# Self-attention with a third unit turned by squares through DRAM, smaller and earlier weight loads, and projections in two steps

### Which function is being tuned?

```python
def _attn(xq, xc, Wq, Wk, Wv, Wo, bo):
    q, k, v = (xq @ Wq), (xc @ Wk), (xc @ Wv)      # split into 16 heads of 64
    attn = softmax(einsum('bnhd,bshd->bhns', q, k) * 64 ** -0.5)
    return einsum('bhns,bshd->bnhd', attn, v).reshape(B, N, 1024) @ Wo + bo

for L in range(2):
    x = _attn(ln(x, g1, b1), ln(x, g1, b1), Wq1, Wk1, Wv1, Wo1, bo1) + x
    x = _attn(ln(x, g2, b2), context, Wq2, Wk2, Wv2, Wo2, bo2) + x
    h, gate = split(ln(x, g3, b3) @ Wp + bp)
    x = (h * gelu(gate)) @ Wf + bf + x
```

### What does the change do?

Self-attention turns units 0 to 2 by squares and only unit 3 by TensorE; cross-attention keeps two and two. The two tiles that held the turned units become one, and the DRAM buffer gets a third part. The projection of all batches but the last is done in two steps, half a row sum in each, in self-attention as well as in cross-attention. The rows of the second group of self-attention are normed at the group's first step, and those of the third and fourth groups have their moments one step and their norm one step sooner; some weight products move by a step. The loads of the feed-forward weights, of the next layer's value weights and of its query and key weights are cut into four, four and eight pieces and begun at other steps: the query and key weights from step 44 of the layer, as the feed-forward weights' splits allow, where they were at steps 52 to 57. At the kernel's start ScalarE's queue loads the parameters and the second half of the first query and key weights. At the boundary of the layers one step does its weight products after the feed-forward residuals.

```diff
 HG = 4
 UPB = HEADS // HG
-BY_SQUARES = 2
-BY_PE = UPB - BY_SQUARES
+BY_SQUARES = (3, 2)
+LATE = (0, 0)
...
-SELF_W_AT = {1: (0, 0, 2, 1, 1, 2, 1, 1), 2: (0, 0, 3, 1, 1, 1, 1, 1), 3: (0, 0, 3, 1, 1, 2, 0, 1)}
-CROSS_W_AT = (2 * [-7] + 3 * [-6] + 2 * [-4] + 3 * [-3] + 2 * [-2] + 2 * [-1] + 2 * [1],
+SELF_W_AT = {1: (0, 0, 2, 1, 1, 1, 2, 1), 2: (0, 0, 3, 1, 2, 1, 1, 0), 3: (0, 0, 3, 1, 2, 1, 0, 1)}
+CROSS_W_AT = ([-7] + 4 * [-6] + [-4] + 3 * [-3] + 3 * [-2] + 2 * [-1] + 2 * [1],
               [2, 2, 4, 5, 5, 6, 6, 7, 9, 9, 10, 10, 12, 13, 14, 17])
 PERIOD = max(FF_Y_AT)
...
                 self.put(base - 2 + a // 2, ("w", L, 0, 0, a))
             for g in range(1, SELF.groups):
-                if (L, g) == (0, 1):
-
-                    self.rows(base, L, 0, g, moments=-6, norm=-2)
+                if g == 1:
+
+                    self.rows(base, L, 0, g, moments=-2 if L else -3, norm=0, early=True)
                 else:
-                    self.rows(base + (g - 1) * U, L, 0, g)
+                    self.rows(base + (g - 1) * U, L, 0, g, moments=-3, norm=-2)
...
+def late(n, b):
+
+    return LATE[n] if b < B - 1 else 0
+
+
 def in_two_steps(n, b):
 
-    return n == 1 and b < B - 1
+    return b < B - 1
+
+
+def weighed_at(S):
+
+    for lag in (PV_LAG, PV_LAG + 1):
+        unit = unit_at(S - lag)
+        if unit and unit[3] == UPB - 1 and lag == PV_LAG + late(*unit[1:3]):
+            return unit
+    return None
+
+
+def projected_at(S):
+
+    for lag in (Y_LAG, Y_LAG + 1, Y_LAG + 2):
+        unit = unit_at(S - lag)
+        if unit and unit[3] == UPB - 1:
+            L, n, b, q, k = unit
+            step = lag - Y_LAG - late(n, b)
+            if step == 0:
+                return unit, (0,) if in_two_steps(n, b) else (0, 1)
+            if step == 1 and in_two_steps(n, b):
+                return unit, (1,)
+    return None, ()
...
-              UNITS + 8: [("wv", 1, 0, 0)], UNITS + 10: [("wv", 1, 0, 1)],
+              UNITS + 18: [("wv", 1, 0, 0)], UNITS + 20: [("wv", 1, 0, 1)],
               PERIOD + 10: [("wv", 1, 1, 0)], PERIOD + 12: [("wv", 1, 1, 1)]}
     for L in range(LAYERS):
...
-        pt = sb("pt", [P, BY_PE, HG * P])
         sq = sb("sq", [P, SQ_RING, SQUARES, HG * SQUARE])
-        pt_sq = sb("pt_sq", [P, BY_SQUARES, SQUARES, HG * SQUARE])
+        pt_sq = sb("pt_sq", [P, UPB * SQUARES, HG * SQUARE])
+        pt = pt_sq[:].rearrange("p (u i) x -> p u (i x)", u=UPB)
         ot = sb("ot", [P, 2, CHUNKS // 2, P])
...
             load_x(0)
             load_raw(0, 0, 0)
-            sp.dma_start(par_sb[:], par).then_inc(par_in, 16)
-            load_raw(0, 0, 1)
             load_x(1)
...
             def store_squares(L, n, b, q, k):
 
-                squares, m = PHASES[n].squares, squares_no(k)
+                squares, m, ab = PHASES[n].squares, squares_no(k), att_batch(L, n, b)
                 sp.wait_ge(squares_turned, m + 1)
-                if k >= UPB:
-                    sp.wait_ge(moved[q], moved_by(k // UPB - 1))
-                sp.dma_start(turns[q, :, 0:squares], sq[:, m % SQ_RING, 0:squares]).then_inc(stored[q], 16)
-
-            def fetch_squares(L, n, b, q, k):
-
-                squares, j_rows = PHASES[n].squares, PHASES[n].J
-                sp.wait_ge(stored[q], 16 * (k // UPB + 1))
-                if k >= UPB:
-                    sp.wait_ge(pv, 2 * att_batch(L, n, b))
+                if ab:
+                    sp.wait_ge(moved[q], moved_by(q, ab - 1))
+                sp.dma_start(turns[q * P:(q + 1) * P, 0:squares], sq[:, m % SQ_RING, 0:squares]).then_inc(stored[q], 16)
+
+            def fetch_squares(L, n, b, q):
+
+                squares, j_rows, ab = PHASES[n].squares, PHASES[n].J, att_batch(L, n, b)
+                sp.wait_ge(stored[q], 16 * stores(q, ab))
+                if ab:
+                    sp.wait_ge(pv, 2 * (ab - 1) + q // 2 + 1)
                 for j in range(squares):
                     rows = min(SQUARE, (j_rows - j * SQUARE + 15) // 16 * 16)
-                    sp.dma_start(pt_sq[j * SQUARE:j * SQUARE + rows, q],
-                                 turns[q, :, j].rearrange("(i c) x -> c i x", i=SQUARES)[0:rows]).then_inc(moved[q], 16)
-
-            RAW_PARTS_AT = (UNITS + 20, UNITS + 21, UNITS + 24, UNITS + 25)
+                    sp.dma_start(pt_sq[j * SQUARE:j * SQUARE + rows, q * SQUARES:(q + 1) * SQUARES],
+                                 turns[q * P:(q + 1) * P, j].rearrange("(i c) x -> c i x", c=SQUARE)[0:rows]).then_inc(moved[q], 16)
+
...
-                    if T in (28, 29):
-                        if T == 28:
-                            sp.wait_ge(item_made, done("p", L, 1, 1, 1))
-                        load_w1_part(L, T - 28)
-                    if T == 32 and L + 1 < LAYERS:
+                    if T in W1_PARTS_AT:
+                        sp.wait_ge(item_made, done("p", L, 1, 1, 1))
+                        load_w1_part(L, W1_PARTS_AT.index(T))
+                    if T in WV_PARTS_AT and L + 1 < LAYERS:
                         splits_done(("wv", L, 1, 1))
-                        load_wv(L + 1, 0)
+                        load_wv_part(L + 1, 0, WV_PARTS_AT.index(T))
+                    if T in RAW_PARTS_AT and L + 1 < LAYERS:
+                        half, part = RAW_PARTS[RAW_PARTS_AT.index(T)]
+                        if half == 0:
+                            splits_done(("f1", L, 0, 1))
+                        load_raw_part(L + 1, 0, half, part, 4)
                     if T == LAYER_UNITS and L + 1 < LAYERS:
...
                 unit = unit_at(S - SQUARES_LAG)
-                if unit and unit[3] < BY_SQUARES:
+                if unit and by_squares(unit[4]):
                     L, n, b, q, k = unit
                     store_squares(*unit)
                     if q:
-                        fetch_squares(L, n, b, q - 1, k - 1)
-                    if q == BY_SQUARES - 1:
-                        fetch_squares(*unit)
+                        fetch_squares(L, n, b, q - 1)
+                    if q == BY_SQUARES[n] - 1:
+                        fetch_squares(L, n, b, q)
             STORES = (FG, B - 2, B)
             start = 0
...
+                    if BY_SQUARES[n] < 2 * half + 2:
+                        pe.wait_ge(pt_s, turned_by_pe(k - UPB + 2 * half + 2))
                     for h in range(half * HEADS // 2, (half + 1) * HEADS // 2):
                         u, t, col = h // HG, h % HG, h % (HEADS // 2) // 2 * P
-                        turned_h = pt_sq[0:J, u, :, t * SQUARE:(t + 1) * SQUARE] if u < BY_SQUARES else pt[0:J, u - BY_SQUARES, t * P:(t + 1) * P]
+                        if u < BY_SQUARES[n]:
+                            turned_h = pt_sq[0:J, u * SQUARES:(u + 1) * SQUARES, t * SQUARE:(t + 1) * SQUARE]
+                        else:
+                            turned_h = pt[0:J, u, t * P:(t + 1) * P]
                         ins = nc.tensor.matmul(ot_ps[half][DH * (h % 2):DH * (h % 2) + DH, col:col + P],
...
-                unit = unit_at(S - Y_LAG)
+                if weighed_at(S):
+                    weigh_values(*weighed_at(S))
                 L, ff_rows = ff_batches_at(S, FF_Y_AT)
-                if unit and unit[3] == UPB - 1 and not closing:
-                    project(*unit, range(1 if in_two_steps(*unit[1:3]) else 2))
-                halved = unit_at(S - Y_LAG - 1)
-                if halved and halved[3] == UPB - 1 and in_two_steps(*halved[1:3]):
-                    project(*halved, (1,))
+                unit, halves = projected_at(S)
+                if unit and not closing:
+                    project(*unit, halves)
                 if closing:
 
                     ff_project(L, ff_rows[0])
                     project(*unit)
                     ff_project(L, ff_rows[1])
                     ff_rows = ff_rows[2:]
+                rows_ahead = S % PERIOD == CLOSING + 3 and S > 0
                 for it in plan.rest.get(S, ()):
-                    item(it)
+                    if not (rows_ahead and it[0] == "w"):
+                        item(it)
                 if B - 1 not in ff_rows:
                     for b in ff_rows:
                         ff_project(L, b)
...
                     for chunks in range(FC - 1), range(FC - 1, FC):
                         for b in ff_rows:
                             ff_project(L, b, chunks)
+                for it in plan.rest.get(S, ()):
+                    if rows_ahead and it[0] == "w":
+                        item(it)
                 for it in plan.late.get(S, ()):
                     item(it)
 
...
-
+                nc.scalar.copy(pt[0:J, q, :], tr_ps[0:J, :]).then_inc(pt_s, 1)
+
+            act.dma_start(par_sb[:], par).then_inc(par_in, 16)
+            cols = CHUNKS // 2 * (P + SELF.E)
+            act.dma_start(raw[:, cols:2 * cols], wqk[0][0, 1]).then_inc(raw_in[1], 16)
...
-                    before, times = (m - SQ_RING) % BY_SQUARES, (m - SQ_RING) // BY_SQUARES + 1
```

(91 more changed lines are left out.)

8 lines of the change are left out of this document (3 added, 5 removed).

### What did one profiled run look like?

How to read it: one execution, slowest core, us unless ns; L and a number is a source line. 1 busy time by engine, 2 the same in 40 slices (tenths; PEclk the granted TensorE clock), 3 DMA queues, 4 the chain that set the end, 5 groups by cost and what they waited for, 6 DMA issues and landing times.

```text
span 416.6 us, 10571 instructions; the slowest of 8 cores (413.4 to 416.6 us)
## 1 busy us (share of the span) xinstructions
PE 406.1 (97%) x3446; PEld 366.0 (88%) x3446; DVE 328.6 (79%) x812; ACT 316.0 (76%) x1311; POOL 171.2 (41%) x220
## 2 busy tenths in 40 slices
PE   8899999999999999989999999999999999999997
PEld 8788988888899998878988899898889999888897
DVE  3999898797879877854779988888977798787654
ACT  3697978777888888875367978788887888878722
POOL 2456564442333764421203447443433235635220
PEclk9999999999999999999999999999999999999999
DMA  8945323324442234533120432321343222223201
GB/s 207 256 131 144 77 90 89 86 76 115 118 133 76 62 87 114 153 92 76 52 88 27 142 101 77 103 84 64 98 116 99 72 71 90 85 85 93 69 3 50
DMA packets 45237, 40.13 MB, mean 96 GB/s; under 512 B 6080, under 2 KB 38336, under 8 KB 45184
## 3 DMA queue, kind: packets, MB, share of 16 engines
q1 hardware_dynamic: 45184, 39.46, 33.0%
HBM read 24.24 MB, written 15.20 MB: 95 GB/s over the span
## 4 chain that ended last, share of the span: by engine, by line
PE 85%; DVE 6%; DMA 3%; ACT 2%; issue 2%; SPq 1%; DVEq 0%
PE ot_ps L757 13%; PE ot_ps L745 13%; PE it_ps L587 10%; PE it_ps L589 9%; PE it_ps L588 9%; PE sc_ps L587 7%; PE tr_ps L722 6%; PE sc_ps L588 6%; PE sc_ps L589 6%; DMA x<-in_x 2%; DVE w_lo L914 2%; PE it_ps L645 1%; PE tr_ps L772 1%; DMA turns<-sq 1%; PE it_ps L607 1%
## 5 line engine op out<-in xcount | busy, mean ns | idle before, releaser
L574 POOL TENSOR_TENSOR probs<-probs,rrec 128x308 f32<-128x308 f32 (+1 forms) x128 | 111.4, 871 | 184.9 <-DVE rrec L1037 183.1
L864 ACT ACTIVATE probs<-sc_ps,nmax 128x128 f32<-128x128 f32 (+1 forms) x512 | 171.4, 358 | 10.5 <-DVE nmax L1006 10.2
L864 ACT ACTIVATION_READ_ACCUMULATOR probs<-sc_ps,nmax 128x1 f32 x512 | 110.5, 216 | 0.0
L914 DVE TENSOR_TENSOR w_lo<-it_ps,w_hi 128x312 fp32r<-128x312 f32 (+1 forms) x128 | 73.1, 577 | 22.5 <-ACT w_hi L838 21.8
L838 ACT CAST w_hi<-it_ps 128x312 fp32r<-128x312 f32 (+1 forms) x128 | 64.7, 512 | 30.0 <-PE it_ps L589 27.0
L1006 DVE TENSOR_REDUCE nmax<-sc_ps 128x4 f32<-128x308 f32 (+1 forms) x128 | 73.2, 572 | 4.4 <-PE sc_ps L589 4.1
L757 PEld LDWEIGHTS ot_ps<-wo_sb,ot 128*128 128x128 f32 x512 | 63.0, 192 | 2.3
L757 PE MATMUL ot_ps<-wo_sb,ot 128*128 128x128 f32 x512 | 64.9, 275 | 0.0
L587 PE MATMUL sc_ps<-w_hi,xt_hi 128*128 128x312 f32 (+1 forms) x128 | 51.4, 401 | 0.0
L923 DVE COPY v_sb<-it_ps 128x512 f32<-128x512 f32 (+1 forms) x64 | 42.8, 672 | 5.5 <-PE it_ps L589 5.3
L875 ACT COPY pt<-tr_ps 128x512 f32<-128x512 f32 (+1 forms) x64 | 37.9, 592 | 11.6 <-PE tr_ps L722 11.3
(11 more groups left out here) (100 smaller groups left out, 793.7 us busy)
## 6 DMA issues: line engine op xcount, KB each, us to landing
pt_sq<-turns SPq DMA_DIRECT2D x192, 64.0 KB, 2.3
turns<-sq SPq DMA_DIRECT2D x32, 256.0 KB, 2.2
turns<-sq SPq DMA_DIRECT2D x32, 192.0 KB, 2.0
wo_sb<-in_wo SPq DMA_DIRECT2D x4, 512.0 KB, 6.7
raw<-in_wqk SPq DMA_DIRECT2D x8, 224.0 KB, 7.3
raw<-in_wqk SPq DMA_DIRECT2D x2, 512.0 KB, 5.6
hid<-in_wv SPq DMA_DIRECT2D x2, 512.0 KB, 6.0
raw<-in_w SPq DMA_DIRECT2D x4, 256.0 KB, 4.0
```

The source lines that it names most:

```text
L574: nc.gpsimd.tensor_tensor(pr, pr, rrec[:, k % PRING, :].unsqueeze(2).to_broadcast([P, HG, J]), ALU.mult).then_inc(probs_normed, 1)
L864: ins = nc.scalar.activation(probs[:, k % PRING, t, 0:ph.J], sc_ps[k % 2][:, t * ph.JP:t * ph.JP + ph.J], ACT.Exp, bias=nmax[:, k % PRING, ...
L914: nc.vector.tensor_tensor(w_lo[:, w_slot(g), cols], src[:, 0:ph.HI * ph.GJ], w_hi[:, w_slot(g), cols].bitcast(F32), ALU.subtract).then_inc ...
```

### How fast was the old version?

| | before |
|---|---|
| time, median of 3 | 417.18 us (417.02 to 420.68) |
| profiled execution: its time, span of its slowest core | 418.58 us, 416.6 us |
| spans of the 8 cores | 413.4 to 416.6 us |
| PE, PEld busy | 406.1 us (97%), 366.0 us (88%) |
| DVE, ACT, POOL busy | 328.6 us (79%), 316.0 us (76%), 171.2 us (41%) |
| chain that ended last | PE 85%, DVE 6%, DMA 3%, ACT 2%, issue 2% |
| DMA | 39.46 MB in 45,184 packets on the main queue, 33% of 16 engines' span |

### Faster or slower?

The edit cost 1.3% of the run time.

| | before | after |
|---|---|---|
| time, median of 3 | 417.18 us | 422.21 us (422.13 to 427.37) |
| ratio | | 1.0131 (95%: 1.007 to 1.0192) |
| profiled execution: time, slowest core | 418.58 us, 416.6 us | 427.37 us, 425.6 us |
| PE, DVE, ACT busy on the slowest core | 406.1, 328.6, 316.0 us | 408.0, 335.5, 308.5 us |
| chain that ended last | PE 85%, DVE 6%, issue 2% | PE 69%, DVE 15%, issue 5% |

What follows compares the result with a forecast made beforehand. The prediction took TensorE to bound both self-attention stages, as long as VectorE keeps up. It summed 417.2 - 9.7 (transposes) + 3.5 (VectorE) - 2.5 (smaller loads) = 408.5 us, between 404 and 415 us.

Steps and rivals of the forecast that it cites:

- 9.7 us of transposes off TensorE: Self-attention: one unit of each of 16 batches no longer goes through TensorE, at 0.60 us a unit; 9.7 us leave the path.
- 3.5 us back to VectorE: Self-attention: some batches become VectorE's, an excess of about 0.9 us each; with jitter of two full engines, 3.5 us lost.
- 2.5 us won by smaller loads: Near the end of cross-attention: smaller, earlier loads avoid a low clock (1.7 us) and a wait (1.6 us or so); 2.5 counted.
- nothing for the rest: Projection in two steps, the parameters' queue and the boundary order: said to move little, no change counted.
- the trip without a term for its time: Self-attention: the third unit makes the trip through DRAM that two others already make; no time counted in the sum.
- its unlikely case: Self-attention: VectorE paces every batch, adding 11 us; the third unit arrives late, clock falls, 3.4 us: about 422 us; slower 0.10.
- The 0.60 us a unit: Self-attention: four transposes of a unit on TensorE, taken as 8.45 us over fourteen batches, 0.60 us each.
- some batches would become VectorE's: Self-attention: uneven batches where VectorE's work exceeds TensorE's, by about 0.9 us each.
- where 13.0 was forecast: Self-attention batch from 83.5 us: VectorE would have 12.34 + 0.69 = 13.0 us against 12.1 on TensorE.
- forecast at 12.3 us: Self-attention batch from 34.6 us: VectorE would have 12.3 us against 11.5 on TensorE.
- the core on which the sum rested: Cross-attention's end: a 5.53 us store of squares, its fetch holding up TensorE, then 12 us at a clock of 0.86.

### Why was the prediction wrong?

The prediction took 9.7 us of transposes off TensorE, gave 3.5 us back to VectorE, counted 2.5 us won by smaller loads and nothing for the rest, and forecast 408.5 us. The kernel took 422.2 us, 1.3% more than before. Two waits that stood in the sum as nothing made the loss, and the saving itself was far smaller than counted.

**The main cause: the third unit's trip through DRAM does not end in time in the first and the last batch of each self-attention.** The third unit and the later weight loads, added to the kernel before, took 423.4 us against 417.0 us. With the third unit left out of those two batches of each layer and kept in the six between, the same kernel took 0.9986 of the time before. On cores whose clock did not fall, the two batches made 2.9 us (416.3 against 413.4 us). SyncE also issues the second unit's fetch later, behind the third unit's store, and the two fetches then follow each other: in one last batch their eight issues took 5.5 us, and the weighing's second half began 2.2 us behind the last of them. In the first batch other loads share the DMA engines, which were busy 84% of the time from 28 to 32 us on one core, and the second unit's fetch landed 4.4 us after its issue. In the last one the steps that follow belong to cross-attention, whose batches take 8 to 10.5 us instead of 12, so the three steps left for store and fetch are shorter. These two reasons are read from the traces; no run separates them. TensorE stood up to 2 us there, and on five of eight cores its clock fell to 0.5 for 3.4 us. The step of the prediction that failed is this one: it added the trip without a term for its time. It named the step less that the third unit has only in its unlikely case. That case came to about 422 us, close to the measured time, but partly by luck: its late third unit with a fall of the clock came, while VectorE did not set the pace in every batch, as it supposed, and it left the opening out. A store took 2.2 us in the median and a fetch as long again behind its four issues, so there was little to spare even where nothing else ran.

**The second cause: the opening, for which no change was counted.** With two queues loading the two halves of the first weights, the first half came later: TensorE waited for it up to 2.3 us (0.26 us at most before), and the three cores that waited longest ran 10.2 to 13.7 us at 1.2 GHz, which by estimate costs half of that, 5 to 7 us. On them the first weighing began 6.3 to 7.3 us later than on a core that kept its clock. With this opening kept and the third unit out of the first and the last batch, the ratio was 1.0055; with the old opening in that kernel 1.0012. The Trainium skill, "DMA: Bandwidth & Descriptors", section "Queues, rings and completion order", says that a DMA engine goes round the queues that have work for it, packet by packet; by that a second queue takes bandwidth from the first half's load, and the landing at 9.2 us on the worst core agrees: before, the one core that waited got it at 7.2 us. These new loads alone, on the kernel before, made 8 of 72 core executions run at a mean clock of 0.988 or less, where none of 104 did before. The two causes do not add in the metric: the slowest core counts, and either is enough to make one core late. That fits what was measured with the opening alone undone (its loads and the norm of the second group's rows): still 422.9 us, against 417.0 us before.

**The size of the saving.** The 0.60 us a unit was the busy time of the transposes taken by themselves, in which the tail of the last, 0.27 us, is counted in full. On the chain the four take 0.44 us (chain of the kernel before, core 4):

```profile
31.77 0.44 PE tr_ps L722 x4
```

So 16 x 0.44 = 7.0 us was the most there was to win on TensorE. With the third unit in the six middle batches alone, two of the seven intervals between weighings in self-attention did shrink by that: 11.78 to 11.33 us, 13.05 to 12.61 us.

**VectorE.** That some batches would become VectorE's was half right. The interval from the fifth weighing to the sixth grew from 12.71 to 13.1 us, where 13.0 was forecast, and TensorE's new waits there are for VectorE's low parts, 0.7 to 0.9 us each. But the forecast size was met by luck, as it is not the turn's 0.69 us that does it: with the turn cut to 0.30 us in all 16 batches this interval and three others stayed, and much of the time went into waits for ScalarE. The first interval, forecast at 12.3 us as VectorE's too, came to 12.4 us on most cores in the first layer (12.07 before) but to 11.8 us in the second (12.01 before), with the third unit in the middle batches alone. Which order of the two engines' work holds these batches was not isolated. With the third unit in the middle batches alone, self-attention became 1.0 us shorter in the second layer on most cores and 0.2 us in the first; the sum had counted 9.7 less 3.5 us, 3.1 us a layer. So even without the late arrivals the forecast would have been missed: that kernel took 0.9986 of the time before, and the forecast was 0.979.

**The other parts.** The reordered rows, weight products and projections, counted as nothing, cost self-attention 1.1 us in the second layer and 1.7 us in the first while two units went by squares. With three in the middle batches the time was within the noise of the time before (1.0012), but cores whose clock stayed up ended at 414.3 us with these parts and at 413.4 us without, and with them the fourth weighing of the first layer stood up to 1.9 us in front of its second half, the one that needs the third unit. Of the 2.5 us for smaller loads little showed on cores that kept their clock: from the last self-attention weighing of the first layer to the last in its cross-attention they took 73.5 to 74.8 us before and 73.5 to 74.3 us after. The wait that the 2.5 us started from, 0.5 to 1.6 us on seven of eight cores before, is gone from the profile after; but the core on which the sum rested took 76.7 us before because its own clock fell there, which no other core's did.

### What carries over to other kernels?

Take a saving from the chain or from intervals between equal points, not from the busy time of a short group: four transposes of 0.60 us busy were worth 0.44 us here. Work moved to a longer trip has to arrive in every batch: check the first one, where start-up loads are in flight, and the last one, where the steps are shorter, and leave the work where it was in those. In a metric of the slowest of eight cores, a gap that lets the clock fall on two of them costs the full fall, and two such causes can hide each other: undoing the opening alone left the whole loss.

### What was not expected of the hardware?

- A gap in front of TensorE can cost more than itself: with stops of 1.5 to 2.9 us in the opening the clock stood at 0.5 for 10.2 or 13.7 us on seven cores, while a stop of 1.26 us on core 5 of the changed kernel, and one of 1.78 us on a core of the kernel before with the new first loads alone, were followed by no fall.
- Freed engine time can leave the intervals as they were: 0.40 us less work for VectorE in each of 16 batches moved four of eight intervals by 0.03 us or less, and the kernel became no faster.
